# Retrieval: eight load buffers, state sums between VectorE's first and second batch, state products ahead of the quotient's transposes

**Profile.** One profiled execution on the slowest core, in us unless ns is written; L12 is line 12 of the kernel. 1 busy time (PEld: TensorE's weight loads), 2 busy tenths in 40 slices (PEclk: granted clock), 3 DMA queues, 4 the chain that ended last, 5 costly groups with the idle time before them and its releaser, 6 DMA issues. The chain is left out here.

```text
span 4629.0 us, 86177 instructions
## 1 busy us (share of the span) xinstructions
PE 3973.9 (86%) x26448; PEld 2795.4 (60%) x26448; DVE 2821.8 (61%) x5176; ACT 1891.8 (41%) x3625; POOL 1389.0 (30%) x1724
## 2 busy tenths in 40 slices
PE   8959999999788888789989989996677767699998
PEld 5534444444255565579978868874555555477776
DVE  7967878778344434245434446664545555588887
ACT  4527777777533323246411124442222222233333
POOL 5522222222113113100000012213333333477776
PEclk9969999999899998889999989997888888899999
DMA  6874445444222222132257734442222222111111
GB/s 220 283 155 86 85 85 93 83 86 81 70 84 80 91 73 90 46 108 102 82 183 237 229 109 144 144 138 84 77 73 74 78 77 68 55 54 54 52 52 52
DMA packets 399180, 476.59 MB, mean 103 GB/s; under 512 B 91793, under 2 KB 302353, under 8 KB 397906
## 3 DMA queue, kind: packets, MB, share of 16 engines
q1 hardware_dynamic: 396754, 464.82, 35.5%
q0 software_dynamic: 2176, 8.39, 0.6%
HBM read 269.60 MB, written 201.88 MB: 102 GB/s over the span
## 5 line engine op out<-in xcount | busy, mean ns | idle before, releaser
L706 ACT ACTIVATE at_pt<-at_st 128x512 f32<-128x512 f32 x1152 | 625.3, 596 | 216.4 <-PE at_st L621 202.2
L743 DVE TENSOR_REDUCE at_parts<-at_sm 128x8 f32<-128x1024 f32 x320 | 390.3, 1220 | 151.4 <-PE at_sm L604 98.2
L573 POOL TENSOR_SCALAR_AFFINE_SELECT at_pt<-at_pt 128x256 f32<-128x256 f32 x512 | 199.5, 408 | 716.8 <-ACT at_pt L706 716.8
L621 PEld LDWEIGHTS at_st<-at_qs,at_ks 64*128 64x128 f32 x1536 | 134.7, 191 | 378.9 <-ACT at_pt L706 336.3
L621 PE MATMUL at_st<-at_qs,at_ks 64*128 64x512 f32 (+3 forms) x1536 | 294.2, 421 | 76.9 <-ACT at_pt L706 52.8
L741 DVE TENSOR_REDUCE at_parts<-at_sm 128x2 f32<-128x1024 f32 x256 | 312.4, 1220 | 32.1 <-PE at_sm L597 28.6
L897 POOL TENSOR_TENSOR di_lg<-di_lg,di_mb 128x1024 f32<-128x1024 f32 x64 | 166.0, 2631 | 544.9 <-ACT di_mb L1000 544.9
L638 PE MATMUL at_o<-at_pt,at_vs 128*32 128x512 f32 (+3 forms) x3072 | 327.1, 514 | 0.7 <-ACT at_nmt L695 0.4
L2071 DVE SCALAR_TENSOR_TENSOR rt_acc<-rt_p_r,rt_gt,rt_acc 128x256 f32<-128x256 f32 x512 | 247.2, 483 | 111.5 <-PE rt_p_r L1942 93.8
L597 PE MATMUL at_sm<-at_ks,at_qs 48*128 48x128 f32 (+3 forms) x2304 | 274.8, 327 | 42.6 <-DMA at_ks<-s_qk_parts 28.0
L2017 ACT ACTIVATE rt_asb<-rt_p_g 128x1024 f32<-128x1024 f32 x128 | 124.0, 1021 | 370.1 <-PE rt_p_g L1921 370.1
(11 more groups left out here) (232 smaller groups left out, 8502.9 us busy)
## 6 DMA issues: line engine op xcount, KB each, us to landing
s_qk_parts<-pr_part_t SPq DMA_DIRECT2D x64, 512.0 KB, 5.0
s_ec_t<-di_ect SPq DMA_DIRECT2D x64, 512.0 KB, 2.6
mx_ect<-s_ec_t SPq DMA_DIRECT2D x64, 512.0 KB, 3.6
at_qs<-s_qk_parts SPq DMA_DIRECT2D x192, 128.0 KB, 4.2
at_ks<-s_qk_parts SPq DMA_DIRECT2D x192, 128.0 KB, 6.6
s_o_t<-at_ot SPq DMA_DIRECT2D x64, 256.0 KB, 2.3
mx_ot<-s_o_t SPq DMA_DIRECT2D x64, 256.0 KB, 3.8
s_v<-pm_vp SPq DMA_DIRECT2D x64, 256.0 KB, 2.3
```

The source lines that it names most:

```text
L621: mm = pe.matmul(st[(2 * n + par) % 3][:, at:at + w], ks[u][half(par, 64), r, j * P:j * P + P], qs[u][half(par, 64), r, q0:q0 + w], start= ...
L706: ac.activation(pt[n % NP][:, par], st[(2 * n + par) % 3][:, :], ACT.Exp, scale=DH ** -0.5) \
L743: ve.tensor_reduce(to[:, :, at:at + 3 * step_of + 1:step_of], sm[m % 2][:, :, :].rearrange("p a (x n) -> p a x n", n=P), AX.X, ALU.max).th ...
```

**Timings so far.**

| what | before |
|---|---|
| median of 3 runs | 4630.83 us (4621.99 to 4639.01) |
| profiled execution's own time | 4630.6 us |
| its span | 4629.0 us |
| granted TensorE clock, mean of the span | 0.926 |
| retrieval stage | 3135 to 3947 us |
| in it: busy PE / DVE / ACT / POOL, from eight windows | 572.3 / 430.8 / 186.8 / 297.4 us |
| granted clock of its eight windows | 0.71, 0.91, 0.83, 0.86, 0.90, 0.83, 0.88, 0.89 |

**Reference program.**

```python
S_chunk = jnp.einsum('bnchk,bnchv->bnhkv', pkc, vc)
S_cum = jnp.cumsum(S_chunk, axis=1)
S_excl = S_cum - S_chunk
inter = jnp.einsum('bnchk,bnhkv->bnchv', pqc, S_excl)
A = jnp.einsum('bnchk,bndhk->bnhcd', pqc, pkc) * tri
intra = jnp.einsum('bnhcd,bndhv->bnchv', A, vc)
denom = jnp.einsum('bnchk,bnchk->bnch', pqc, z) + EPS
attn_out = ((inter + intra) / denom[..., None]).reshape(B, T, D) @ Wo.T
x_out = x + attn_out
h_retrieved = jnp.einsum('btn,bthk,bnhkv->bthv', gates_cached, pq, S_cum)
return gate_current * x_out + h_retrieved
```

**Modification.** The five tiles that a step loads get eight buffers in place of four, so a load waits for the finish of the tile eight before it. The queue issues the load of a step ahead of its store, and stores seven steps behind. On TensorE the state sums' matmuls move ahead of the wait for ScalarE's second copy and of the quotient's transposes, and the third of four batches is read ahead of the values. On VectorE the states are kept between the first and the second batch, and the quotient is made ahead of the third of four batches. In the parts left out, `i % 4` of the load buffers becomes `i % NL` in the same way.

```diff
@@ -1720,6 +1720,7 @@
 RB = 4
+NL = 8
 PAIR = 2 * TILES
 STATES = [2 * (i % TILES) + 1 for i in range(PAIR)]
 FILLS = [-(-n // RB) for n in STATES]
...
@@ -1763,11 +1764,11 @@
         of2 = ph.sb("of2", [P, 2])
         of4 = ph.sb("of4", [P, 4])
         of8 = ph.sb("of8", [P, 8])
-        qkT = ph.sb("qkT", [P, 4, 4, P])
-        pk = ph.sb("pk", [P, 4, D])
-        vp = ph.sb("vp", [P, 4, H, VP])
-        gt = ph.sb("gt", [P, 4, W1])
-        xn = ph.sb("xn", [P, 4, D])
+        qkT = ph.sb("qkT", [P, NL, 4, P])
+        pk = ph.sb("pk", [P, NL, D])
+        vp = ph.sb("vp", [P, NL, H, VP])
+        gt = ph.sb("gt", [P, NL, W1])
+        xn = ph.sb("xn", [P, NL, D])
         qx = ph.sb("qx", [P, 2, 2, 2, P])
         asb = ph.sb("asb", [P, 2, 2, 8, P])
         st = ph.sb("st", [P, 2 * 2 * TILES, 2, 8, ONE])
...
@@ -1790,8 +1791,8 @@
 
         const_in = ph.sem("const_in")
         passed = ph.sem("passed")
-        sig = lambda name, unit=1: ph.event(name, unit, credit=5)
-        loaded = [sig(f"loaded{u}", 16 * 5) for u in range(4)]
+        sig = lambda name, unit=1: ph.event(name, unit, credit=NL)
+        loaded = [sig(f"loaded{u}", 16 * 5) for u in range(NL)]
         stored = [sig(f"stored{u}", 2 * 16) for u in range(2)]
         q_spread = sig("q_spread")
         acc_begun = sig("acc_begun")
...
@@ -1814,7 +1815,7 @@
         projected = sig("projected")
         s_done = sig("s_done")
         block = ph.block()
-        quarter = lambda k, i: k * (PAIR // 4) + i // 4
+        eighth = lambda k, i: k * (PAIR // NL) + i // NL
         half = lambda k, i: k * (PAIR // 2) + i // 2
         slot = lambda i, n: i // TILES * (2 * TILES) + n
         links = lambda k, i, n: acc_link(k * LINKS_BEFORE[PAIR] + LINKS_BEFORE[i] + n)
...
@@ -1833,25 +1834,29 @@
                 sp.dma_start(dst, src).then_inc(const_in, 16)
             ph.give_credits(sp)
 
+            def load(t, k, i):
+                u = i % NL
+                sp.wait_ge(*s_done(t + 1 - NL))
+                for dst, src in ((qkT[:, u], qk_t[t].rearrange("p (c t) -> p c t", t=P)),
+                                 (pk[:, u], pk_d[t]),
+                                 (vp[:, u], v_d[t].rearrange("p (h d) -> p h d", d=VP)),
+                                 (gt[:, u], gates_d[t]), (xn[:, u], xn_d[t])):
+                    sp.dma_start(dst, src).then_inc(loaded[u].sem, 16)
+
+            def store(t, k, i):
+                sp.wait_ge(*s_done(t + 1))
+                for r in range(2):
+                    sp.dma_start(s1[t].rearrange("p (c r x) -> p r c x", c=2, r=2)[:, r],
+                                 so[:, i % 2].rearrange("p (r c x) -> p r c x", c=2, r=2)[:, r]) \
+                        .then_inc(stored[i % 2].sem, 16)
+
             def body(k, i):
-                if at := behind(k, i, 4):
-                    t, _, j = at
-                    sp.wait_ge(*s_done(t + 1))
-                    for r in range(2):
-                        sp.dma_start(s1[t].rearrange("p (c r x) -> p r c x", c=2, r=2)[:, r],
-                                     so[:, j % 2].rearrange("p (r c x) -> p r c x", c=2, r=2)[:, r]) \
-                            .then_inc(stored[j % 2].sem, 16)
                 if at := behind(k, i, 0):
-                    t, _, j = at
-                    u = j % 4
-                    sp.wait_ge(*s_done(t - 3))
-                    for dst, src in ((qkT[:, u], qk_t[t].rearrange("p (c t) -> p c t", t=P)),
-                                     (pk[:, u], pk_d[t]),
-                                     (vp[:, u], v_d[t].rearrange("p (h d) -> p h d", d=VP)),
-                                     (gt[:, u], gates_d[t]), (xn[:, u], xn_d[t])):
-                        sp.dma_start(dst, src).then_inc(loaded[u].sem, 16)
-
-            rounds_of(sp, body, 4)
+                    load(*at)
+                if at := behind(k, i, NL - 1):
+                    store(*at)
+
+            rounds_of(sp, body, NL - 1)
             for u in range(2):
                 sp.wait_ge(*stored[u](ALL // 2))
 
...
@@ -1861,10 +1866,10 @@
-                gp.wait_ge(*loaded[i % 4](quarter(k, i) + 1))
+                gp.wait_ge(*loaded[i % NL](eighth(k, i) + 1))
-                    ins = gp.tensor_tensor(qx[:, i % 2, :, m], qkT[:, i % 4, 0:2],
+                    ins = gp.tensor_tensor(qx[:, i % 2, :, m], qkT[:, i % NL, 0:2],
...
@@ -1918,17 +1923,17 @@
-                        mm = pe.matmul(p_a[:, r, c], qkT[rows, i % 4, 2 + c], qx[rows, i % 2, c], start=True, stop=True)
+                        mm = pe.matmul(p_a[:, r, c], qkT[rows, i % NL, 2 + c], qx[rows, i % 2, c], start=True, stop=True)
-                pe.wait_ge(*loaded[i % 4](quarter(k, i) + 1))
+                pe.wait_ge(*loaded[i % NL](eighth(k, i) + 1))
-                        mm = pe.matmul(p_s[:, seg, c], pk[rows, i % 4, c * P:c * P + P],
-                                       vp[rows, i % 4, 8 * c:8 * c + 8, 0:ONE], start=True, stop=True)
+                        mm = pe.matmul(p_s[:, seg, c], pk[rows, i % NL, c * P:c * P + P],
+                                       vp[rows, i % NL, 8 * c:8 * c + 8, 0:ONE], start=True, stop=True)
...
@@ -1986,12 +1991,14 @@
                     products(*new)
                 for f in range(min(fills - 1, 2)):
                     read_states(*old, f)
+                if newer:
+                    add_states(*newer)
                 if new:
                     pe.wait_ge(*a_copied(2 * new[0] + 2))
                 if done:
                     turn_on(*done)
-                if newer:
-                    add_states(*newer)
+                if fills == 4:
+                    read_states(*old, 2)
                 if old:
                     if done:
                         pe.wait_ge(*on_copied(done[0] + 1))
...
@@ -2000,8 +2007,6 @@
                     if newer:
                         pe.wait_ge(*s_kept(8 * newer[0] + 8))
                     project(*done)
-                if fills == 4:
-                    read_states(*old, 2)
                 if old:
                     turn_values(*old)
                     read_states(*old, fills - 1)
...
@@ -2085,22 +2090,25 @@
                 ve.wait_ge(*projected(t + 1))
                 ve.wait_ge(*stored[i % 2](half(k, i)))
                 ve.wait_ge(*links(k, i, STATES[i]))
-                ve.scalar_tensor_tensor(out=so[:, i % 2], in0=p_w, scalar=gt[:, i % 4, 0:1], in1=acc[:, i % 4],
+                ve.scalar_tensor_tensor(out=so[:, i % 2], in0=p_w, scalar=gt[:, i % NL, 0:1], in1=acc[:, i % 4],
                                         op0=ALU.mult, op1=ALU.add).then_inc(s_done.sem, 1)
 
             def body(k, i):
                 newer, _, old, done = (behind(k, i, lag) for lag in range(4))
                 fills = FILLS[old[2]] if old else 0
-                for f in range(min(fills - 1, 2)):
-                    weigh(*old, f)
+                if fills > 1:
+                    weigh(*old, 0)
                 if newer:
                     keep_states(*newer)
+                if fills > 2:
+                    weigh(*old, 1)
                 if done:
                     finish(*done)
-                if fills == 4:
+                if old:
+                    divide(*old)
+                if fills > 3:
                     weigh(*old, 2)
                 if old:
-                    divide(*old)
                     weigh(*old, fills - 1)
 
             rounds_of(ve, body, 3)
...
```

More of the change, by code:

```diff
@@ L1882, in begin @@
                 gp.tensor_tensor(acc[:, i % 4].rearrange("p (r c x) -> p r c x", r=2, c=2),
-                                 xn[:, i % 4].rearrange("p (c r x) -> p r c x", r=2, c=2),
-                                 gt[:, i % 4, 0:1].unsqueeze(2).unsqueeze(3).broadcast_to((P, 2, 2, SEG)),
+                                 xn[:, i % NL].rearrange("p (c r x) -> p r c x", r=2, c=2),
+                                 gt[:, i % NL, 0:1].unsqueeze(2).unsqueeze(3).broadcast_to((P, 2, 2, SEG)),
                                  ALU.mult).then_inc(acc_begun.sem, 1)
@@ L1941, in read_states @@
                         rows = slice(SEG * r, SEG * r + SEG)
-                        mm = pe.matmul(p_r[:, bank_pair(i, f), r, c, 0:(n1 - n0) * SEG], qkT[rows, i % 4, c],
+                        mm = pe.matmul(p_r[:, bank_pair(i, f), r, c, 0:(n1 - n0) * SEG], qkT[rows, i % NL, c],
                                        st[rows, slot(i, n0):slot(i, n1), c, 4 * r:4 * r + 4, 0:DH], start=True, stop=True)
@@ L1949, in values @@
                     for h in range(4):
-                        mm = pe.matmul(p_o[h * VP:h * VP + VP, g], vp[:, i % 4, 4 * g + h],
+                        mm = pe.matmul(p_o[h * VP:h * VP + VP, g], vp[:, i % NL, 4 * g + h],
                                        asb[:, i % 2, g // 2, 4 * (g % 2) + h], start=True, stop=True,
@@ L1964, in turn_values @@
                     for c in range(2):
```

(4 more changed lines are left out.)

**Effect.** The kernel now needs 3.9% less time.

The kernel with the change takes 4442.99 us, median of four runs (4434.96 to 4458.76), against 4626.41 us before (4619.52 to 4639.01): a ratio of 0.9605, 95% interval 0.957 to 0.964, so about 183 us less. The forecast was 4522 us with a range from 4475 us; the direction was right, the size was not.

What follows compares the result with a forecast made beforehand. The prediction took a chain around the retrieval loop, with three waits on TensorE, to bound the stage, no engine being full. Its terms, 86 + 35 - 15, gave about 106 us less: 4522 us, range 4475 to 4570 us.

Steps and rivals of the forecast that it cites:

- the load's wait goes: Retrieval stage: with eight buffers, TensorE's matmuls no longer wait for a tile's load, about 86 us less over the stage.
- the orders shorten two other waits: TensorE's waits for the kept states (50.4 us) and for ScalarE's copies (45.5 us) shrink, 35 us for both.
- the next products wait longer for the quotient: Finish and quotient stand behind VectorE's second batch, so the next products' wait of 34.0 us may grow by some 15 us.
- TensorE's busy time was put in at about 607 us: In the retrieval stage TensorE's matmuls are busy for some 607 us, so it is not full.
- the way to a slower kernel: If denser matmuls brought the granted clock from about 0.86 to 0.6, TensorE's 607 us become some 870, kernel about 4690 us.
- the load held the loop: Each tile's load waits for the finish four tiles before: store, five loads, landing; that loop alone is 11.4 us a tile.
- the steps would fall to 10 us with few states: Retrieval steps fall to about 10 us with few states, 11 in the middle, and stay near 12 with 15 states.

**Why the prediction was wrong.**

The main cause of the gain: in the retrieval stage TensorE stood still in turn for the load of the next tile and for VectorE to add that tile's sums to the states (the kept states). Both waits had to go together, and with most of the gaps gone TensorE's clock stayed longer at its upper level. The stage fell from 814.3 to 633.8 us, and the gain has two parts: 104.9 us less of TensorE's idle time, which the forecast had (106 us), and 75.6 us less of its busy time for the same matmuls, which it had not.

Three kernels, each with one part of the change more than the one before it, and one with the two orders but without the buffers, show where this comes from. Stage, busy and idle are of the retrieval stage in one profiled execution; the last two columns are the mean time from one tile's finish to the next, in steps in which VectorE adds up one or two batches of states, and three or four:

| kernel | kernel's time, us | stage, us | TensorE busy | idle | clock | 1-2 batches | 3-4 batches |
|---|---|---|---|---|---|---|---|
| before | 4633.72 | 814.3 | 572.3 | 242.0 | 0.85 | 12.0 | 12.4 |
| eight load buffers | 4575.96 | 762.4 | 552.0 | 210.4 | 0.88 | 10.1 | 12.7 |
| and VectorE's order | 4484.63 | 662.4 | 507.3 | 155.1 | 0.94 | 9.6 | 10.1 |
| and TensorE's order (the change) | 4442.99 | 633.8 | 496.7 | 137.1 | 0.94 | 8.9 | 9.9 |
| the two orders, four buffers | 4660.07 | 836.9 | 587.2 | 249.7 | 0.81 | 13.0 | 12.2 |

Before took 4626.41 us beside the runs of the change and 4633.72 us beside those of the buffers alone. In this sequence the three parts brought 51.9, 100.0 and 28.6 us of the stage; by the medians of the whole kernel, from 4633.72 us on, it is 57.8, 91.3 and 41.6 us, so each is known to some 10 us. The buffers pay only in the steps with one or two batches, since in the others TensorE's projection then waits for VectorE to keep the new states instead. The two orders without the buffers made the kernel slower, since more of TensorE's work then stands behind the wait for the load (185.2 us in the stage against 95.5).

The forecast was a sum: the load's wait goes (86 us), the orders shorten two other waits (35 us), and the next products wait longer for the quotient (15 us). That is 106 us less, and 4631 - 106 gives 4525 us where the forecast says 4522. Point by point:

- The step that failed and put the time outside the range: the sum had no term for the clock in the kernel's favour. TensorE's busy time was put in at about 607 us as if it stayed; summed by groups, it fell from 606.8 to 534.4 us, and the time in which TensorE was busy at all by 75.6 us, as the granted clock of the stage rose from 0.85 to 0.94. Together with the 106 us forecast this gives 4445 us from 4626.41; measured were 4442.99. The forecast named the clock as the way to a slower kernel, if denser matmuls brought it down. It went the other way: in this kernel the lower level, 1.2 GHz, came behind gaps in which TensorE did nothing, and with fewer gaps more of the stage ran at 2.4 GHz.
- That the load held the loop, and that its wait would go: right. It fell by 79.6 us, from 95.5 us in the stage to 15.9; the forecast's 86 us scaled the middle of the stage up to the whole, but what lay outside was the first tile's wait, which no buffer removes. Perfetto Trace Analysis, a page of the Trainium skill, says in its section on the optimization strategy that the same gap coming again and again can mean too few buffers; the trace agrees, with 48 such waits before and one after. But with the buffers alone TensorE's idle time fell by 31.6 us only, since the projection's wait for the kept states rose from 50.4 to 104.1 us.
- That the orders would be worth 35 us, less 15: mis-sized, and the second step that failed. Behind the buffers they took 73.3 us of idle time and 55.3 us of busy time out of the stage, 128.6 us together. The forecast set them against a wait that was 50.4 us only because the wait for the load hid the rest of it. In the full change the two waits named fell by 72.3 us (50.4 to 21.3 for the kept states, 47.5 to 4.3 for ScalarE's second copy), and 37.8 us came back in waits for the first copy and for the copied quotient. That these net to about 35 us does not make the term right.
- That the next products' wait for the quotient would grow by 15 us: wrong in sign. It fell from 34.2 to 24.8 us. Instead the reads of the batches came to wait for VectorE, 17.0 us against 0.6.
- That the steps would fall to 10 us with few states and 11 in the middle, and stay near 12 with 15 states: too high. With one or two batches the mean was 8.9 us, with three or four 9.9, and the longest regular step, with four, 10.5.
- That the sum of the idle time was right, 106 us forecast and 104.9 measured, is luck in good part: 86 us for the buffers against 31.6, and 20 us for the orders against 73.3, two errors of opposite sign.

That the clock follows the gaps was tested, not only read. With the kernel before left as it was and 86.9 us of useless matmuls put into its waits, the clock of the stage rose from 0.85 to 0.93, its own matmuls took 53.5 us less, and the kernel was faster by a ratio of 0.9952 (0.9929 to 0.9974). With the kernel that has the eight buffers and TensorE's order but VectorE's old order, the projection made twice more in the wait for the kept states brought the clock from 0.86 to 0.93 and the stage from 744.1 to 714.2 us. TensorE: Matmul & The Clock Gate, a page of the Trainium skill, describes in its section on psum-queue depth-cycling how short idle times between groups of matmuls, if frequent enough, make the clock go back and forth between its two levels; the traces here agree, with the stage's clock at 0.85 before and 0.94 with the gaps mostly closed.

What stays open: how much of the 180.5 us the clock alone is worth. The busy time fell by 20.3 us with the buffers, by 44.7 with VectorE's order on top and by 10.6 with TensorE's, so most of it comes with VectorE's order; with TensorE's order first it is 0.4 for that one and 54.9 for VectorE's. But a microsecond of busy time is not one of the stage: where the clock was raised by added matmuls alone, 44.9 us less of the kernel's own matmuls gave 29.9 us of the stage in one kernel, and 53.5 us gave 11.7 in the kernel before. Faster matmuls and shorter waits feed each other in one loop, and no run separates them fully. VectorE's order also moves two things, the keeping of the states ahead of the second batch and the quotient ahead of the third of four; no run has one without the other.

**What to carry to other kernels.**

Where one engine waits for two others in turn around a loop, the size of the second wait in the trace is only what the first has left of it: price a change that removes both by walking through a step with the first wait gone, not by adding the rows. When a change closes gaps of TensorE in a stage whose granted clock is well under 1.00, add a term for the clock: the same matmuls get shorter, here by 75.6 us of busy time in a stage of 814.3, of which the stage may give back only a part. And let the engine that others wait for do its short, awaited work between its long batches: here eight small operations moved ahead of VectorE's second batch, and the quotient ahead of the third of four, were worth 100.0 us of the stage once the loads were early, with no work saved.

**What the runs showed of the hardware.**

A kernel that does more can be a little faster: 86.9 us of added matmuls in TensorE's waits, and a ratio of 0.9952 to the kernel without them. In the kernel with eight buffers and TensorE's order alone, a single gap of TensorE of 2.6 us stood between 6.0 us at full clock (granted 1.00) and 7.4 us at the lower level (0.50), in which four matmuls of the projection took 2.07 us in place of 1.13. With the projection made twice more in a wait of the same kind, the matmuls behind it took 1.13 us at a granted clock of 1.00. A shorter gap need not be followed by a fall: in the kernel before, one tile's state sums waited 1.80 us for the load, and the 6.5 us behind them ran at a granted clock of 1.00.
